# Two-layer interaction kernel: the first quarter of the second layer's stored products is loaded by field and multiplied during the last tile, the layer weights are held in 128 rows, and small operations change engine and place in the loop

### What does this kernel compute?

```python
def _cin(inputs, params):
    res = inputs
    outs = []
    for wq, wk, wv, cw in params:
        x0_wk = inputs * wk
        x0_wv = inputs * wv
        xi_wq = res * wq
        phi = jnp.einsum('bfk,bgk->bkfg', x0_wk, xi_wq)
        alpha = jax.nn.softmax(phi, axis=2)
        x = alpha * jnp.transpose(x0_wv, (0, 2, 1))[:, :, :, None]
        x = x.reshape(Bb, Kk, -1)
        out = jnp.einsum('bkc,cj->bjk', x, cw[0])
        outs.append(out)
        res = out
    cat = jnp.concatenate(outs, axis=1)
    return cat.sum(axis=-1)
```

### Which lines change?

- The weights `cw0` and `cw1` are laid out in 128 rows (padded) instead of 124 and 125, each loaded without splitting; `cw0` is issued right behind the identity matrix, and the bulk of `x_rows` moves from the start to turn 0 of the loop.
- The first quarter of z is loaded in five pieces of 10 (the last: 8) fields, each with a signal of its own. Pieces 0 and 1 are issued ahead of the last part of `cw1`, the others after the last tile but one is stored. Six of its 16 rounds are placed between the spreads and channel sums of the last tile; the products go to the banks of `psA`.
- In the loop, TensorE's stream is turned (the end of one turn is emitted with the start of the next), the second spread of the second half comes two chunks earlier, and the first spread waits for each part of the reciprocal by itself.
- The copy of z out of PSUM moves from ScalarE to VectorE, three small subtractions move from VectorE to GpSimd, and some small casts and the first layer's exponential change place.

```diff
...
-ARG_BACK = [4, 2, 4, 3, 3, 3, 3, 3, 3, 2]
-Q_STEPS, Q_CASTS = 5, 4
+ARG_BANK = [0, 1, 2, 1, 0, 2, 1, 0, 1, 2]
+ARG_BACK = [3, 3, 3, 2, 4, 3, 3, 3, 2, 4]
+Q_STEPS, Q_DIFFS, Q_CASTS = 2, 3, 4
 MISC = 6
 Z_DMAS = 8
+Z_PIECES = ((0, 10), (10, 20), (20, 30), (30, 40), (40, 48))
+ROUNDS1 = 16
...
 
 def live(T):
...
+
+        def turned_tiles_of(engine, body, between):
+
+            body(FIRST, FIRST % 2, 0)
+            for t in range(FIRST, LOOP0):
+                body(t, t % 2, 1)
+                between(t)
+                body(t + 1, (t + 1) % 2, 0)
+            with engine.Fori(LOOP0 // 2, LOOP1 // 2) as pair:
+                for s in range(2):
+                    body(pair * 2 + s, s, 1)
+                    body(pair * 2 + s + 1, 1 - s, 0)
+            for t in range(LOOP1, END):
+                body(t, t % 2, 1)
+                between(t)
+                if t + 1 < END:
+                    body(t + 1, (t + 1) % 2, 0)
...
-            for dst, src in ((ident[:], ident_d), (ones_f[:], sum_f), (bck_f, bcast_k), (ones_k[:], sum_k),
-                             (cmask[:], col_mask), (wvu[:], wv_units)):
+            for dst, src in ((ident[:], ident_d), (cw0_sb[:], cw0), (ones_k[:], sum_k), (ones_f[:], sum_f),
+                             (cmask[:], col_mask), (wvu[:], wv_units), (bck_f, bcast_k)):
                 sp.dma_start(dst, src).then_inc(loaded, 16)
-            sp.dma_start(cw0_sb[0:CH0, 0:NCH0 - 1, :], cw0[0:CH0 * (NCH0 - 1)].rearrange("(c p) j -> p c j", p=CH0)).then_inc(loaded, 16)
-            sp.dma_start(cw0_sb[0:C0 - CH0 * (NCH0 - 1), NCH0 - 1, :], cw0[CH0 * (NCH0 - 1):C0]).then_inc(loaded, 16)
-            sp.dma_start(x_all[:, X_FIRST * F:NX], x_rows[:, X_FIRST * F:NX]).then_inc(loaded_x_rest, 16)
...
-            def load_cw1(c0, c1):
-                sp.dma_start(bigf[0:CH1, c0 * J:c1 * J], cw1[:, c0 * J:c1 * J]).then_inc(loaded_cw1, 16)
+            def load_cw1(c0, c1, signal):
+                sp.dma_start(bigf[:, c0 * J:c1 * J], cw1[:, c0 * J:c1 * J]).then_inc(signal, 16)
...
+            def load_first(k):
+                lo, hi = Z_PIECES[k]
+                for b in range(BT):
+                    rows = slice(32 * b, 32 * (b + 1))
+                    dst = zb[rows, 0, lo * G:hi * G] if lo < F else arg0[rows, 0]
+                    sp.dma_start(dst.rearrange("p (f g) -> p f g", g=G), z_dram[0:32, lo:hi, b]).then_inc(z_piece[k], 16)
+
             def between(t):
-                if t == -1:
+                if t == 0:
+                    sp.dma_start(x_all[:, X_FIRST * F:NX], x_rows[:, X_FIRST * F:NX]).then_inc(loaded_x_rest, 16)
                     sp.wait_ge(bck_ready, 1)
-                    load_cw1(52, NCH1)
+                    load_cw1(52, NCH1, loaded_cw1)
                 if t == TILES - 5:
                     sp.wait_ge(small0, TILES)
-                    load_cw1(0, 25)
+                    load_cw1(0, 25, loaded_cw1)
                 if t == TILES - 1:
+                    sp.wait_ge(z_done, 2 * TILES - 3)
+                    for s in range(2):
+                        sp.wait_ge(z_stored[s], 16 * Z_DMAS * (TILES // 2 - 2))
+                    load_first(0)
+                    load_first(1)
                     sp.wait_ge(v_built, TILES)
-                    load_cw1(25, 52)
+                    load_cw1(25, 52, loaded_cw1_mid)
                 if t == TILES:
                     sp.wait_ge(misc_done, MISC * TILES)
                     sp.wait_ge(z_done, 2 * TILES - 2)
-                    for s in range(2):
-                        sp.wait_ge(z_stored[s], 16 * Z_DMAS * (TILES // 2 - 1))
-                    load_z(0)
+                    for k in range(2, len(Z_PIECES)):
+                        load_first(k)
...
-                pe.wait_ge(part_step, 4 * (t + 1))
                 if pos(2 * i + p):
                     pe.wait_ge(norm_done, 2 * i + p)
-                for j in range(2):
-                    for n in range(3):
+                for n in range(3):
+                    if h == 0 and p == 0:
+                        pe.wait_ge(part_step, 4 * t + (1, 3, 4)[n])
+                    for j in range(2):
                         mm = nc.tensor.matmul(psB[:, j * G:(j + 1) * G], bck[:, h, 2 * p + j, :], r_part[:, n, :],
-                                              start=n == 0, stop=n == 2)
+                                              start=n == 0 and j == 0, stop=n == 2, skip_group_check=True)
                 mm.then_inc(spread_done, 1)
...
+            def last_product(n, r):
+                if n == 0 and r == 0:
+                    pe.wait_ge(loaded_cw1, 32)
+                if n == 0 and r == 6:
+                    pe.wait_ge(loaded_cw1_mid, 16)
+                pe.wait_ge(f_cp, n * ROUNDS1 + r + 1)
+                for c in range(4 * r, 4 * r + 4):
+                    mm = nc.tensor.matmul(psA[:, n % 3, 0:J], y0T[0:CH1, (c % 8), :], big[0:CH1, c, :], start=c == 0, stop=c == NCH1 - 1)
+                mm.then_inc(f_mm, 1)
+
+            def last_round(n, r):
+                m = n * ROUNDS1 + r
+                if m == 0:
+                    pe.wait_ge(misc_used, MISC * TILES)
+                    pe.wait_ge(q_steps, Q_STEPS * (TILES - 1) + 1)
+                if m >= 2:
+                    pe.wait_ge(f_cp, m - 1)
+                if n == 0 and r % 4 == 0:
+                    pe.wait_ge(z_piece[r // 4], 16 * BT)
+                if r == 4 * FB * G // CH1 // 4:
+                    pe.wait_ge(z_added, n + 1)
+                for c in range(4 * r, 4 * r + 4):
+                    mm = nc.tensor.transpose(psM[0:CH1, r % 2, (c % 4) * P:(c % 4 + 1) * P], zb[:, n % 2, c * CH1:(c + 1) * CH1], ident[:])
+                mm.then_inc(f_tr, 1)
+                if r == 0 and n > 2:
+                    pe.wait_ge(f_out, n - 2)
+                if r:
+                    last_product(n, r - 1)
+                if r == ROUNDS1 - 1:
+                    last_product(n, r)
...
+                    def last_chunks():
+                        chunks(7)
+                        if live(T):
+                            l0_product(T, 9, 11)
+                        if live(t - 1):
+                            spread(t - 1, 1, 1)
+                        if ends(t):
+                            first_rounds(2)
+                        chunks(8)
+                        if live(T):
+                            l0_product(T, 11, NCH0)
+                        chunks(9)
+
+                    if h == end == 1:
+                        last_chunks()
+                    if end:
+                        continue
                     if h == 0 and live(t):
...
                             spread(t - 1, 0, 0)
+                        if ends(t):
+                            first_rounds(2)
                         chunks(6)
                         if live(T):
                             l0_transpose(T, 2)
+                        chunks(7)
+                        if live(T):
                             l0_transpose(T, 3)
-                        chunks(7)
...
                             spread(t - 1, 0, 1)
+                        if ends(t):
+                            first_rounds(1)
                         chunks(9)
...
                     else:
                         if live(t):
                             sums(t, 0, (e + 3) % 4)
-                        if live(t - 1):
+                        if ends(t):
+                            spread(t - 1, 1, 0)
+                            ksum(t - 1, 0, 1 - s, (e + 1) % 4)
+                            first_rounds(1)
+                        elif live(t - 1):
                             ksum(t - 1, 0, 1 - s, (e + 1) % 4)
                             spread(t - 1, 1, 0)
...
-                        if live(T):
-                            l0_product(T, 11, NCH0)
-                        chunks(9)
-                        if live(t - 1):
-                            spread(t - 1, 1, 1)
...
-                if t == 0:
+                if t == -1:
                     pe.wait_ge(bck_ready, 1)
 
-            tiles_of(pe, body, between)
...
+            turned_tiles_of(pe, body, between)
+
+
+            for r in range(next_round[0], ROUNDS1):
+                last_round(0, r)
+            for n in range(1, B // P):
+                pe.wait_ge(z_loaded[n % 2], 32 * BT * ((n - 1) // 2 + 1))
+                for r in range(ROUNDS1):
+                    last_round(n, r)
...
-            def z_copy(T, s):
-
-                act.wait_ge(z_done, 2 * T + 2)
-                if pos(T - 1):
-                    act.wait_ge(z_stored[s], 16 * Z_DMAS * (T // 2))
-                nc.scalar.copy(zS[:, s], psZ[:, 0:2 * G]).then_inc(z_copied, 1)
-
...
+            def q_diff(T, s, step):
+                q, m, r = (qf[:, n, :] for n in range(3))
+                if step == 0:
+                    pool.wait_ge(q_casts, Q_CASTS * T + 1)
```

(108 more changed lines are left out.)

4 lines of the change are left out of this document (removed).

### Where does the old version spend its time?

The page is one execution under the profiler, slowest core; times in us unless marked ns, Lnnn a source line. Parts: engine busy times, 40 slices in busy tenths (PEclk is TensorE's granted clock), DMA queues, the critical chain, the costliest instruction groups (busy, mean ns, idle before and its releaser), DMA issues.

```text
span 2849.5 us, 103040 instructions
## 1 busy us (share of the span) xinstructions
PE 2702.4 (95%) x34688; PEld 2206.9 (77%) x34688; DVE 2107.5 (74%) x2697; ACT 1877.5 (66%) x4353; POOL 1899.0 (67%) x1353
## 2 busy tenths in 40 slices
PE   3899999999999999999999999999999999999679
PEld 3678787878777878787787778787878787887479
DVE  4678887888777878787878778787878787876500
ACT  2677777776767676767676767676777777775322
POOL 6777777777777777777777776767676767673000
PEclk8999999999999999999999999999999999999889
DMA  5222222222222222222222222222222222223494
GB/s 155 67 57 54 54 54 55 54 54 53 56 53 54 53 55 54 57 50 57 52 59 48 60 49 60 48 61 48 61 47 61 48 61 47 60 54 85 89 168 86
DMA packets 418487, 177.96 MB, mean 62 GB/s; under 512 B 338771, under 2 KB 417683, under 8 KB 417811
## 3 DMA queue, kind: packets, MB, share of 16 engines
q1 hardware_dynamic: 418442, 177.34, 27.5%
HBM read 96.39 MB, written 80.77 MB: 62 GB/s over the span
## 4 chain that ended last, share of the span: by engine, by line
PE 80%; ACT 8%; issue 6%; SPq 2%; DMA 2%; DVE 1%; POOL 1%; ACTq 0%; DVEq 0%; POOLq 0%
PE psM L389 18%; PE psS L336 16%; PE psA L320 14%; PE psZ L362 12%; PE psB L347 8%; ACT E L508 5%; ACT y0T L519 3%; PE psZ L482 3%; PE psM L381 3%; PE psZ L367 3%; PE psM L395 2%; PE psM L492 1%; DMA cw_sb<-cw 1%; SPq L270 1%; SPq L213 1%
## 5 line engine op out<-in xcount | busy, mean ns | idle before, releaser
L508 ACT ACTIVATE E<-psA 128x400 f32<-128x400 f32 x2560 | 1174.2, 507 | 527.0 <-PE psA L320 513.0
L772 DVE TENSOR_TENSOR E<-E,psB 128x2000 f32<-128x2000 f32 x512 | 1138.3, 2223 | 360.9 <-PE psB L347 360.9
L320 PE MATMUL psA<-q_st,a_diag 128*128 128x200 bf16 x5120 | 746.7, 252 | 24.0 <-ACT E L508 13.6
L389 PE MATMUL psM<-cw_sb,y0T 124*128 124x200 f32 (+1 forms) x3328 | 732.9, 341 | 0.0
L660 POOL TENSOR_TENSOR arg<-arg,rec 128x1600 f32<-128x1600 f32 x128 | 368.5, 2879 | 452.3 <-DVE rec L733 452.3
L320 PEld LDWEIGHTS psA<-q_st,a_diag 128*128 128x128 bf16 x5120 | 510.2, 119 | 158.2 <-ACT E L508 65.4
L389 PEld LDWEIGHTS psM<-cw_sb,y0T 124*128 124x128 f32 (+1 forms) x3328 | 534.5, 192 | 0.3 <-ACT y0T L519 0.2
L336 PE MATMUL psS<-E,ones_f 128*32 128x200 f32 x10240 | 491.1, 337 | 0.1
L662 POOL TENSOR_TENSOR arg<-arg,s 128x1600 f32<-128x1600 f32 x128 | 467.4, 3651 | 10.0
L336 PEld LDWEIGHTS psS<-E,ones_f 128*32 128x32 f32 x10240 | 306.6, 110 | 122.2 <-issue 0.6
L362 PE MATMUL psZ<-E,v_st 128*32 128x200 f32 x8192 | 396.1, 334 | 5.0 <-DVE E L772 5.0
(11 more groups left out here) (47 smaller groups left out, 1971.9 us busy)
## 6 DMA issues: line engine op xcount, KB each, us to landing
q_st<-q_parts SPq DMA_DIRECT2D x256, 200.0 KB, 3.6
a_diag<-a_parts SPq DMA_DIRECT2D x2048, 3.8 KB
q_parts<-q_out SPq DMA_DIRECT2D x128, 250.0 KB, 2.0
E<-z_dram SPq DMA_DIRECT2D x16, 1000.0 KB, 12.3
q_parts<-q_out SPq DMA_DIRECT2D x128, 100.0 KB, 2.0
z_dram<-zS SPq DMA_DIRECT2D x512, 25.0 KB, 1.6
z_dram<-zS SPq DMA_DIRECT2D x512, 12.5 KB, 1.4
q_parts<-q_out SPq DMA_DIRECT2D x128, 50.0 KB, 1.8
```

The costliest lines, as they stand in the source:

```text
L320: mm = nc.tensor.matmul(psA[:, bank, j * G:(j + 1) * G], a_diag[:, s, u, :, fa], q_st[:, s, u, :], start=True, stop=True)
L389: mm = nc.tensor.matmul(psM[:, 0, 0:J], y0T[0:n, c, :], cw0_sb[0:n, c, :], start=i == 0, stop=i == NCH0 - 1)
L508: nc.scalar.activation(E[:, e, c // 2, (c % 2) * 2 * G:(c % 2 + 1) * 2 * G], psA[:, ARG_BANK[c], 0:2 * G], ACT.Exp).then_inc(exp_done, 1)
L772: v.tensor_tensor(x, x, psB[:, 0:2 * G].unsqueeze(1).to_broadcast((P, FA, 2 * G)), ALU.mult).then_inc(norm_done, 1)
```

### How long did it take before?

| what | value |
|---|---|
| median of 3 runs | 2842.98 us (2840.89 to 2847.33) |
| profiled execution | 2851.44 us, span 2849.5 us |
| TensorE busy | 2702.4 us, 95% of the span |
| VectorE, ScalarE, GpSimd busy | 2107.5, 1877.5, 1899.0 us |
| share of the DMA queue | 27.5% of 16 engines' span |
| mean granted TensorE clock | 0.984 of full speed |

### Faster or slower?

Run time went down by 2.7%.

| kernel | median | ratio to before, 95% interval |
|---|---|---|
| before | 2842.74 us | |
| changed | 2765.34 us (2764.48 to 2766.03) | 0.9725 [0.9708, 0.9742] |

The change takes 77.4 us off. The forecast was 33 us, with 2786 us as the lower bound of its range. Some words for what follows: a turn is the work of one tile, in two halves of ten chunks; a chunk is two matmuls into one bank of PSUM (TensorE's output memory), which one exponential of ScalarE empties; a spread is six matmuls that spread reciprocals over the rows for a multiplication by VectorE; the seam is where one turn ends and the next begins.

The account below looks back on a forecast made before the run. The prediction took TensorE to bound the loop, busy 984.73 of 1000 us. From 2843 us it took 9 (start), 21 (end) and 3 (loop), giving 2810 us, between 2786 and 2828 in 8 of 10 cases.

Parts of the forecast that it names:

- The start: Before the loop: TensorE waits for the load of cw0; issued third and over all rows, it gives 9 us.
- The end: After the last channel sum: first quarter of z done early, second lands near 2737 us, end at 2827.5 not 2849.5; 21 us.
- the two terms: The gains counted at both ends of the kernel: 9 us at the start and 21 us at the end.
- a tail: Kernel's end: 2 us added behind the 88.5 us of the last three quarters of z.
- The loop: Rolled loop: lighter VectorE and ScalarE, earlier spread, room on GpSimd give 3 of 39 idle us, doubt in both directions.
- The bound: Rolled loop: TensorE busy 984.73 of 1000 us, so moving work between other engines gives at most 15 us in 1000.
- the way to a loss: Loop: turned order makes TensorE wait for VectorE or ScalarE, 0.3 us in 126 turns, 38 us, 2851 us; slower: 0.07.

### Why was the prediction wrong?

**The main cause.** Most of the gain came from the loop, where TensorE stood for a chain over three engines: ScalarE did the first layer's exponential behind three others, VectorE's sum and then its multiplication waited for that, and TensorE's last spread of a turn (six matmuls that spread reciprocals over the rows) waited for the multiplication. With both ends changed and the old loop the kernel took 2819.2 us, 31 less than the kernel before beside it; with the loop changed too (and only its branch moved, which is worth nothing) it took 2764.8 us, 54 less again. That is 85 us where the first comparison of the two kernels had 77, as the kernel before varies by some us. From 2819.2 us on, in the old loop, the new order of the PSUM banks brought 2811.2 us, three small subtractions moved off VectorE 2805.6, and the exponential ahead of those three 2750.9. The last step, two lines that move one instruction and add no work anywhere, is worth 55 us on top of the other two: VectorE's wait of 1.46 us is gone, and the turn fell from 20.21 to 19.81 us. At the seams in the two traces this is, in every second turn, 0.32 us of the spread's own wait and 0.33 us in the step behind it, where the loop's branch lies, and in the others 0.08 us; the first and the last are the chain itself, and that the step behind goes with them is seen, its reason open (below). These three steps give 68 us, more than the loop's 54. The changed kernel has them too, and gives 20 us back by its early spread and gains 5 by the spread in parts (both below): 2750.9 + 20 - 5 = 2766, and it took 2765.3 us.

**The start: right.** The forecast said that TensorE's first work waits for the load of cw0, and that 9 us go when it is issued third over 128 rows. The load landed 5.9 us after its issue, TensorE began at 21.27 instead of 31.33 us, and 9.6 us were left of it at the second layer's first matmul. The Trainium skill ("DMA: Bandwidth & Descriptors", section "Why a DMA increments its semaphore by 16 and not by 1") says that a transfer is spread over the largest number of engines up to 16 that divides the slowest dimension of both its sides, which gives 4 for 124 rows and 16 for 128. The trace agrees: 1300 KB in 128 rows landed in 5.9 us, while in 124 rows 1162.5 KB and a small rest, issued from 4.5 us on, released TensorE only at 31.3. No run here changed the rows without the order.

**The end: right, and for the reason given.** The forecast had the second quarter of z as the new limit, since the transfers run at full share, and counted 21 us. From the last reciprocal to the end of the span the time fell from 169.4 to 147.7 us, and TensorE waits 14.89 us for the second quarter. With both ends alone changed the kernel gained 31.1 us; the two terms said 30. Two small misses cancel in it: the second quarter was there 54 us behind the last reciprocal, not 57, and from then on it took 93.8 us, not 90.5, because the forecast left 2 us for a tail that its own count of before has at 5.

**The loop: the step that failed.** The forecast put the gain of the loop at 3 us out of 39 idle ones, and bounded it by TensorE's idle share, 15 us in 1000. The turn went from 20.30 to 19.92 us, 19 us in 1000 and about 45 in the rolled loop, and TensorE's busy share rose to 1000 of 1000. The size was the main miss: the 3 us came from lighter work on VectorE and ScalarE and room on GpSimd, without a wait of TensorE that this would shorten, and nearly all of the idle time went. The profile before had the middle of the chain, a wait of VectorE's sum for ScalarE's exponential in each turn (60.7 us between 500 and 2500 us), and its end, 98 waits of the spread's weight loads for VectorE (16.4 us); the forecast used neither. The bound failed as well, by less: matmuls that follow each other with small waits still count as busy, so the idle share is not the most that can be had. With exponential, subtractions and banks changed and the rest of the loop old, TensorE did 13383 matmuls in 991 busy us and the turn was 19.81 us; the changed kernel did 13309 in 1000.

**What the change's other parts do.** Turning TensorE's stream, which the forecast named as the way to a loss, does nothing: with the branch back between two tiles the kernel took 2764.8 us. Neither does the engine of the copy of z (2764.6 us with ScalarE). The spread in parts gives 5 us (2770.2 without). The bank order is worth about 8 us on the old loop but 90 in the changed one (2855.3 us with the old order). The timeline puts that down to the last spread, which the change also moved two chunks forward, where it no longer gives ScalarE time to empty the bank of chunk 9 before the next tile's chunk 1 needs it (TensorE stands 0.48 us there). That move is a loss by itself: with the spread at the end again and all else as changed the kernel takes 2745.4 us, 20 less, since the spread also covers ScalarE's copy ahead of the first layer's channel sum.

**What stays open.** The move of the exponential was not tried without the other two steps, nor was it undone in the changed kernel. Every second turn of the kernel before was 0.35 us longer, at the point of the loop's branch behind a spread that had waited; when the spread no longer waits, this goes too. That the branch shows only where TensorE's queue has run empty fits all runs, but no run took it out of the loop. The Trainium skill ("TensorE: Matmul & The Clock Gate", section "Architectural detail: the array is 16× 32×32, not 1× 128×128") gives TensorE a queue of 64 instructions from which weight loads are pulled ahead. By that, a branch met with matmuls still queued would cost nothing, and the two kernels with the branch at different places agree (2765.3 and 2764.8 us).

### What carries over to other kernels?

An engine at 98% in a rolled loop is still worth a look at its waits: follow each one back over all engines to the instruction that stands too late in a stream with slack, and move that one. Here, removing one wait of such a chain only handed it to the next engine (8 and 6 us, then 55 for the third), so read the waits again after each step before calling a part useless. The order of buffers and the place of the work that covers their reuse are best judged together: here the old order of banks cost 90 us with the spread in its new place and about 8 in the old loop, and the new order with the spread in its old place was the fastest of all.

### What was not expected of the hardware?

- In the old loop with the new banks, TensorE's first chunk behind the branch starts at 1529.12 us and the trace puts its wait of 0.38 us down to an exponential; the one that it needs (chunk 7's) had ended at 1526.96, and the next chunk's (chunk 8's) at 1527.83. Behind a spread that had waited, the step from the spread to the next chunk is 0.84 us at the branch and 0.52 elsewhere. The Trainium skill ("Advanced Engine Details and Errata", section "Control Flow Timing") has about 51 ns for a branch and 108 ns with a comparison. The 0.32 us here are for all that the loop does at its seam, of which no run tells the parts apart.
- TensorE does 13309 matmuls in 1000 us at a busy time of 999.99, and 13397 at 999.99 with the last spread moved back: a busy share of 100% left 0.7% to be had.
